# Separate stack buffers for the first batch, and the second batch's queries, keys and maxima moved within the pipeline's fill

## The edit

- While the pipeline fills, batch 0 uses stacks of its own: `q_first` in the memory of `gT_lo`, `k_first` in that of `h3_parts` and `gates`, which later phases need. The feed-forward weights, which were loaded into `gates` before their split, are loaded into the memory of `q_st` instead; both splits end before batch 1's stacks are written there.
- fill0 ends with the values of batch 0. A new phase, fill0b, holds the maxima of batch 0 (stage M), with the first norm of batch 1 and its queries before them, and its keys after the first eleven.
- fill1 begins with the stacks of batch 1. Its maxima come two by two between the attention steps of batch 0 from step 6 on; the values of batch 1 come at the end.
- The 30 transfers of the remaining weights are issued by GpSimd instead of SyncE, after the maxima of batch 0 have been turned.
- VectorE fills `k_first` with ones at the start.

```diff
-        q_st = sb("q_st", [P, NP, T], f32r)
+        q_st, q_stage = sb_over("q_st", [P, NP, T], f32r, "q_stage", [P, NP, T], f32)
-        h3_parts, gates = sb_over("h3_parts", [P, 2, NF, T], f32r, "gates", [P, 4, NF, T], f32)
+        h3_parts, gates = sb_over("h3_parts", [P, 4, NF, T], f32r, "gates", [P, 4, NF, T], f32)
-        ff_f32 = gates[:, :, :, :].rearrange("p (w k) f t -> p w (k f t)", w=2)
+        q_first, k_first = gT_lo, h3_parts[:, :, :, :].rearrange("p k f t -> p (k f) t")
+        ff_f32 = q_stage[:, :, :].rearrange("p (w k) t -> p w (k t)", w=2)
...
-            + attend(15, 18) + steps_of("Pstack1 Pload_rest Btable_gelu Pv.0 Bln3T Pv.1 Bff1.0"))
+            + attend(15, 18) + steps_of("Pstack1 Btable_gelu Pv.0 Bln3T Pv.1 Bff1.0"))
...
-        ORDERS = {"fill1": (
-            steps_of("Pload_p Aload_ctx Aload_x") + attend(0, 3) + steps_of("Pln1_stat.0 Pln1_stat.1 Pln1_stat.2 Pln1_stat.3 Pln1_rstd") + attend(3, 4)
-            + steps_of("Pln1_norm") + attend(4, 6) + steps_of("Pln1T Pq") + attend(6, 7) + steps_of("Pk") + attend(7, 8)
-            + steps_of("Pstack0") + attend(8, 18) + steps_of("Pstack1 Aprepare.1 Pv.0 Pv.1") + maxes(0, NMAX)
-            + steps_of("Psplit Pnegm Abias_a Aready ActxT Ak2 Av2"))}
+        ORDERS = {"fill0": steps_of("Pln1_stat.0 Pln1_stat.1 Pln1_stat.2 Pln1_stat.3 Pln1_rstd Pln1_norm Pln1T Pload_p Pq Pk Pstack0 Pstack1 Pv.0 Pv.1"),
+                  "fill0b": (
+            steps_of("Pln1_stat.0 Pln1_stat.1 Pln1_stat.2 Pln1_stat.3 Pln1_rstd Pload_rest Pln1_norm Pln1T Pprepare.0 Pq") + first_maxes(0, 11)
+            + steps_of("Pk") + first_maxes(11, NMAX) + steps_of("Msplit Mnegm Pprepare.1")),
+                  "fill1": (
+            steps_of("Pstack0 Pstack1 Aload_ctx Aload_x") + attend(0, 6) + maxes(0, 2) + attend(6, 7) + maxes(2, 4)
+            + attend(7, 8) + maxes(4, 6) + attend(8, 9) + maxes(6, 8) + attend(9, 10) + maxes(8, 10) + attend(10, 11) + maxes(10, 12) + attend(11, 12) + maxes(12, 14)
+            + attend(12, 13) + maxes(14, 16) + attend(13, 14) + maxes(16, 18) + attend(14, 15) + maxes(18, 20) + attend(15, 16) + maxes(20, 22) + steps_of("Psplit Pnegm Aprepare.1 Aready Abias_a") + attend(16, 18)
+            + steps_of("ActxT Ak2 Pv.0 Pv.1 Av2"))}
...
             def load_p(b, _):
-                if now.phase == "fill0":
+                if now.phase == "fill0b":
                     return
-
-                sp.wait_ge(S["h1"], n("h1", b, 0))
-                sp.dma_start(x_ln[:, :, :], x_v[b[0] + b[1]]).then_inc(S["x_in"], 16)
+                ahead = now.phase == "fill0"
+                sp.wait_ge(S["h1"], n("h1", b, NF * ahead))
+                sp.dma_start(x_ln[:, :, :], x_v[b[0] + b[1] + ahead]).then_inc(S["x_in"], 16)
...
             def parts_out(b, name, dram):
 
+                if now.phase == "fill0b":
+
+                    for half in range(2):
+                        sp.wait_ge(S[f"{name}_stacked{half}"], n(f"{name}_stacked{half}", b, 0))
...
-                    if now.phase != "fill0":
+                    if now.phase == "fill1":
+                        sp.wait_ge(prepared, 4)
+                    elif now.phase != "fill0":
                         sp.wait_ge(S["exp_done"], n("exp_done", b, (half - 1) * len(ST_UNITS) // 2))
-                    stack(b, "q", half, d_q, Q_SLOTS, q_st)
-                    stack(b, "k", half, d_k, K_SLOTS, k_st)
+                    stack(b, "q", half, d_q, Q_SLOTS, q_first if now.phase == "fill0" else q_st)
+                    stack(b, "k", half, d_k, K_SLOTS, k_first if now.phase == "fill0" else k_st)
...
+            def load(dst, src):
+                loads[w_in] += 16
+                pool.dma_start(dst, src).then_inc(w_in, 16)
+
+            def load_rest(b, _):
+
+                if now.phase != "fill0b":
+                    return
+
+                pool.wait_ge(S["nmT_done"], 1)
+                for row, v in ((bproj_sa_row, l0_bproj_sa), (bproj_ca_row, l0_bproj_ca), (bff2_row, l0_bff2),
+                               (btok_row, l1_b_proj), (gout_row, l1_g_out), (bout_row, l1_beta_out)):
+                    load(row[:, :], v.rearrange("(a n) -> a n", a=1).broadcast_to((P, D)))
...
             dve.memset(k_st[:, :, :].bitcast(f32), 1.0).then_inc(consts_dve, 1)
+            dve.memset(k_first[:, :, :].bitcast(f32), 1.0).then_inc(consts_dve, 1)
...
             def prepare(b, w):
-                if now.phase != ("fill0", "fill1")[w]:
+                if now.phase == "fill1":
+                    dve.wait_ge(w_in, N_LOAD)
+                    dve.tensor_scalar(w_n[:, 0:NF, :], w_n[:, 0:NF, :], 0.5, None, ALU.mult).then_inc(prepared, 1)
+                if now.phase != "fill0b":
                     return
...
             def scores(b, u):
+                q, k = (q_first, k_first) if now.phase == "fill0b" else (q_st, k_st)
...
             def scores_T(b, st):
+                q, k = (q_first, k_first) if now.phase == "fill1" else (q_st, k_st)
```

More of the change, by code:

```diff
@@ L203, in maxes, with first_maxes @@
             return [("P", "max", u) for u in range(lo, hi)]
+        def first_maxes(lo, hi):
+            return [("M", "max", u) for u in range(lo, hi)]
         ORDER = (
@@ L231, in build @@
         ORDER += steps_of("Aready Bn.0 Bn.1 Abias_a")
-        ORDERS = {"fill1": (
-            steps_of("Pload_p Aload_ctx Aload_x") + attend(0, 3) + steps_of("Pln1_stat.0 Pln1_stat.1 Pln1_stat.2 Pln1_stat.3 Pln1_rstd") + attend(3, 4)
-            + steps_of("Pln1_norm") + attend(4, 6) + steps_of("Pln1T Pq") + attend(6, 7) + steps_of("Pk") + attend(7, 8)
-            + steps_of("Pstack0") + attend(8, 18) + steps_of("Pstack1 Aprepare.1 Pv.0 Pv.1") + maxes(0, NMAX)
-            + steps_of("Psplit Pnegm Abias_a Aready ActxT Ak2 Av2"))}
-        AHEAD = {"P": 3, "A": 2, "B": 1, "F": 0}
-        PHASES = {"fill0": (-3, "P"), "fill1": (-2, "AP"), "fill2": (-1, "BAP"), "loop": (0, "FBAP"),
+        ORDERS = {"fill0": steps_of("Pln1_stat.0 Pln1_stat.1 Pln1_stat.2 Pln1_stat.3 Pln1_rstd Pln1_norm Pln1T Pload_p Pq Pk Pstack0 Pstack1 Pv.0 Pv.1"),
[7 more added lines that the diff above has]
+            + steps_of("ActxT Ak2 Pv.0 Pv.1 Av2"))}
+        AHEAD = {"P": 3, "M": 2, "A": 2, "B": 1, "F": 0}
+        PHASES = {"fill0": (-3, "P"), "fill0b": (-2, "MP"), "fill1": (-2, "AP"), "fill2": (-1, "BAP"), "loop": (0, "FBAP"),
                   "drain0": (B - 3, "FBA"), "drain1": (B - 2, "FB"), "drain2": (B - 1, "F")}
@@ L245, in build @@
                   for name, (j, stages) in PHASES.items()}
-        BEFORE = {"fill0": [], "fill1": ["fill0"], "fill2": ["fill1"], "loop": ["fill2", "loop"],
+        BEFORE = {"fill0": [], "fill0b": ["fill0"], "fill1": ["fill0b"], "fill2": ["fill1"], "loop": ["fill2", "loop"],
                   "drain0": ["loop"], "drain1": ["drain0"], "drain2": ["drain1"]}
@@ L380, in free @@
                         phase = BEFORE[phase][0]
-                    stage, name, _ = LAST.get((phase, ring, k), (None, None, 0))
+                    stage, name, c = LAST.get((phase, ring, k), (None, None, 0))
                     if name is not None and name not in names:
                         names.append(name)
-                        if now.phase != "loop" and now.batch(stage)[1] <= 0:
-                            continue
-                        pe.wait_ge(S[name], n(name, now.batch(stage), 0))
+                        if "loop" in (now.phase, phase):
+                            pe.wait_ge(S[name], n(name, now.batch(stage), 0))
+                        else:
+                            pe.wait_ge(S[name], n(name, (0, PHASES[phase][0] + AHEAD[stage]), c))
             return TILES[ring][k]
@@ L400, in full @@
             else:
-                j = PHASES[now.phase][0]
-                ahead = sum(FILLS.get((phase, ring, k), 0) for phase, (at, _) in PHASES.items()
-                            if at < j and phase != "loop")
+                j, order = PHASES[now.phase][0], list(PHASES)
+                ahead = sum(FILLS.get((phase, ring, k), 0) for phase in order[:order.index(now.phase)]
+                            if phase != "loop")
                 name = f"{ring}_full{k}"
@@ L438, in build @@
         consts_dve = es.enter_context(nc.semaphore("consts_dve"))
-        N_ZERO, N_CONST, N_CONST_DVE, N_PREPARED = 7, 3, 6, 5
+        N_ZERO, N_CONST, N_CONST_DVE, N_PREPARED = 7, 3, 7, 5
         N_FIRST = 16 * (len(COLS) + 2)
@@ L449, in _, with load @@
         def _(sp):
-            loads = {first_in: 0, w_in: 0}
-            def load(dst, src, arrived=w_in):
+            loads = {first_in: 0}
+            def load(dst, src, arrived):
                 loads[arrived] += 16
@@ L465, in _ @@
                              w.rearrange("(f p) n -> p f n", p=P)).then_inc(ff_in, 16)
-            def load_rest(b, _):
-                if now.phase != "fill0":
[L470 to L486, removed]
             now = Now()
             def load_p(b, _):
-                if now.phase == "fill0":
```

(40 more changed lines are left out.)

## The program it belongs to

```python
# layer 0, per batch, x: [512, 256], H = 16 heads of 16
h = layer_norm(x, g1, b1)
q, k, v = split(h @ Wqkv)
x = x + softmax(causal(q k^T / 4)) v @ Wproj_sa + bproj_sa
x = x + cross_attention(layer_norm(x, g2, b2), ctx)      # 64 rows of context, 192 features
x = x + gelu(layer_norm(x, g3, b3) @ Wff1 + bff1) @ Wff2 + bff2
# layer 1: tokens from ctx, softmax routing, gates u and r, candidate, last norm
out = ln((1 - u) * x + u * cand)
```

## Baseline

| what | value |
|---|---|
| median of three runs | 2331.57 us |
| the profiled execution's own time | 2333.65 us |
| its span | 2331.9 us |
| TensorE busy (x14788) | 2174.1 us, 93% |
| VectorE busy | 1420.3 us, 61% |
| ScalarE busy | 1000.8 us, 43% |
| GpSimd busy | 347.9 us, 15% |

### Profiler output for the unedited kernel

The page is one execution under the profiler, slowest core; times in us unless marked ns, Lnnn a source line. Parts: engine busy times, 40 slices in busy tenths (PEclk is TensorE's granted clock), DMA queues, the critical chain, the costliest instruction groups (busy, mean ns, idle before and its releaser), DMA issues.

```text
span 2331.9 us, 37008 instructions
## 1 busy us (share of the span) xinstructions
PE 2174.1 (93%) x14788; PEld 1312.8 (56%) x14788; DVE 1420.3 (61%) x2828; ACT 1000.8 (43%) x1683; POOL 347.9 (15%) x463
## 2 busy tenths in 40 slices
PE   4889999999999999999999999999999999999876
PEld 2355647565564756556474655657556565746453
DVE  4465657566575756657575666757566675755443
ACT  1425354453535445353543525354462534445232
POOL 1000021201102020120202012020200202020211
PEclk8679999999999999999999999999999999999888
DMA  7413012030301303020120302113020211200000
GB/s 170 128 39 91 10 41 81 22 91 22 96 14 40 82 22 91 22 91 19 40 82 22 91 22 83 27 40 74 31 91 22 76 34 40 73 22 1 10 10 9
DMA packets 82475, 120.72 MB, mean 52 GB/s; under 512 B 15360, under 2 KB 38080, under 8 KB 82304
## 3 DMA queue, kind: packets, MB, share of 16 engines
q1 hardware_dynamic: 80000, 109.96, 16.9%
q0 software_dynamic: 2304, 8.39, 1.0%
HBM read 75.32 MB, written 41.94 MB: 50 GB/s over the span
## 4 chain that ended last, share of the span: by engine, by line
PE 84%; DVE 7%; ACT 6%; issue 1%; SPq 1%; POOL 1%; DMA 0%; DVEq 0%; ACTq 0%; POOLq 0%
PE bank L1306 11%; PE bank L1069 8%; PE acc L1187 7%; PE wide L1170 6%; PE bank L1239 5%; PE bank L1226 5%; PE wide L1124 4%; PE bank L1057 4%; PE bank L1254 3%; PE wide L1198 3%; PE bank L1244 3%; PE bank L1258 3%; PE bank L1255 3%; PE bank L1214 3%; PE acc L1306 3%; PE bank L1145 2%
## 5 line engine op out<-in xcount | busy, mean ns | idle before, releaser
L728 ACT ACTIVATE probs<-wide 128x1024 f32<-128x1024 f32 (+3 forms) x512 | 334.8, 704 | 302.2 <-PE wide L1175 300.3
L892 DVE TENSOR_REDUCE negm<-wide 128x2 f32<-128x768 f32 (+3 forms) x352 | 383.1, 1120 | 18.8 <-PE wide L1132 16.9
L615 POOL TENSOR_TENSOR rstd<-ve,neg_half 128x4 f32<-128x4 f32 x96 | 97.5, 1016 | 1911.2 <-DVE ve L849 1911.2
L1124 PE MATMUL wide<-k_st,q_st 48*128 48x128 f32 (+3 forms) x1024 | 185.8, 408 | 19.6 <-DMA k_st<-d_k 10.0
L1170 PE MATMUL wide<-q_st,k_st 50*128 50x512 f32 (+3 forms) x1024 | 190.4, 406 | 11.6 <-ACT probs L728 6.2
L1187 PE MATMUL acc<-probs,v_sa 128*32 128x512 f32 (+3 forms) x2048 | 192.7, 449 | 3.5 <-DVE weighed_sb L923 3.4
L1170 PEld LDWEIGHTS wide<-q_st,k_st 50*128 50x128 f32 x1024 | 97.7, 187 | 149.1 <-issue 76.9
L1124 PEld LDWEIGHTS wide<-k_st,q_st 48*128 48x128 f32 x1024 | 92.4, 197 | 107.2 <-issue 67.5
L1254 PE MATMUL bank<-wff_hi,gT_hi 128*128 128x256 f32 x512 | 149.2, 291 | 0.0
L1255 PE MATMUL bank<-wff_lo,gT_hi 128*128 128x256 f32 x512 | 142.9, 279 | 0.0
L1258 PE MATMUL bank<-wff_hi,gT_lo 128*128 128x256 f32 x512 | 142.8, 279 | 0.0
(11 more groups left out here) (165 smaller groups left out, 4154.0 us busy)
## 6 DMA issues: line engine op xcount, KB each, us to landing
q_st<-d_q SPq DMA_DIRECT2D x192, 128.0 KB, 3.3
k_st<-d_k SPq DMA_DIRECT2D x192, 128.0 KB, 3.4
d_q<-parts SPq DMA_DIRECT2D x64, 256.0 KB, 2.0
d_k<-parts SPq DMA_DIRECT2D x64, 256.0 KB, 2.0
x_ln<-in_x_dram SPq DMA_DIRECT2D x16, 512.0 KB, 4.2
xs<-in_x_dram SPq DMA_DIRECT2D x16, 512.0 KB, 3.9
out_dram<-gates POOLq DMA_DIRECT2D x16, 512.0 KB, 3.4
gates<-in_L_xattn_Wff_dram SPq DMA_DIRECT2D x2, 1024.0 KB, 6.7
```

What stands on the lines that cost most here:

```text
L728: act.activation(probs[:, st % 2, 2 * pr:2 * pr + 2, kb * P:T], ps[:, :, 0:T - kb * P], ACT.Exp, scale=ATT_SCALE).then_inc(S["exp_done"], 1)
L892: dve.tensor_reduce(negm[:, qb, h:h + 2 * per].rearrange("p (m e) -> p e m", e=2), ps[:, :, 0:per * w].rearrange("p a (h w) -> p a h w", w ...
L1124: pe.matmul(ps[:, e, at:at + w], q_st[64 * e:64 * e + SA_K, m, qb * P:qb * P + P], k_st[64 * e:64 * e + SA_K, m, 0:w], start=(i < 2), stop ...
```

## A guess before measuring

VectorE was taken to bound both stretches of maxima in the fill. 41 us off, 18.8, 4, 5 and 3 us back left about 11 us gained, plus 4 from the clock: about 15 us faster, 2317 us, range 2308 to 2328.

## On the chip

New time over old: 1.0044, so close to no change.

The changed kernel takes 2343.08 us, the median of six runs (2341.53 to 2346.36); the kernel before took 2331.93 us beside it (six runs). The ratio is 1.0044, with a 95% interval of 1.0034 to 1.0054. The profiled execution took 2341.53 us, with a span of 2339.8 us, against 2331.9 us before.

A forecast was written before the change was run, and what follows sets the result against it.

The forecast's parts named there:

- The way to a loss that the prediction named: End of first filling phase: 30 GpSimd transfers at 3 us each, weights 90 us later, stall about 29 us, 2346 us; slower 0.08.
- the second batch's projections: Inside the first batch's attention: projections with their transposes leave it, some 12 us off.
- its maxima as a stretch of their own: First filling phase, 126.05 to 151.03 us: the second batch's VectorE-bound maxima spread between attention steps, 25 us stretch goes.
- what lay between: Just ahead of the second maxima: second weight split and the values, 4.55 us, goes or moves.
- the maxima's matmuls: Between the first batch's attention steps: the second maxima's matmuls come back, 18.8 us at mostly full clock.
- waits: Among interleaved scores and maxima: some 4 us come back, since both share two wide buffers.
- a longer stretch of first maxima: First batch's maxima, paced by VectorE: 5 us of key projection lengthens them; their start should not move.
- the values: Behind the first batch's attention: the second batch's values come back, 3 us.
- A clock already high in the second phase: Start of the second filling phase: a clock already high there should give 4 us more.
- bound by VectorE: Both stretches of maxima in the fill: 23.77 and 23.58 us of VectorE work, TensorE granted only 0.50 and 0.56.

## Review

### Why the prediction was wrong

The prediction was 2317 us, 15 us less than before; the change took 2343.08 us, 11 us more. The way to a loss that the prediction named, weights that arrive too late because GpSimd needs 3 us to issue each, was priced at 2346 us. That is near the measured time by luck: the weights were not late.

**The main cause of the slowdown is a collision of transfers.** The 30 weight transfers, moved to GpSimd, run from 77 us on, beside the first batch's four rows of maxima and the second batch's 24 stack transfers. The stacks landed in 12.6 and 13.5 us instead of some 3.3, the attention started 3.8 us later than it could (a wait of 8.9 us for the rows instead of 5.15), and TensorE then stood still for 5.4 us until the second batch's keys were there. With one wait changed, so that the weights start when the first stacks have landed (near 51 us), both losses went, the stacks landed in 3.2 and 3.5 us, and the kernel took 2334.14 us, 1.0006 of before (0.9997 to 1.0016): 8.9 of the 11 us.

The step that failed was to look at the move of the weights only as a matter of when they arrive. They arrived before they were needed: GpSimd issued each of them in 0.5 to 0.8 us, not 3, and was through at 93.7 us, not near 166. What they did to the transfers beside them was put at nothing; it was 9.2 us of waits. The Trainium skill says in "DMA: Bandwidth & Descriptors", section "Issuing engines are not separate DMA queues", that transfers started by different engines run on the same 16 DMA engines and interleave. The trace agrees: a DMA share of 1.00 in 85 to 99 us, and 12.6 us to land instead of 3.2.

**Why nothing was gained without the collision.** With the weights early, the second filling phase starts 1.5 us earlier than before (157.02 against 158.57 us) and ends 2.3 us earlier (295.10 against 297.38); 11 and 15 were predicted. The prediction took the second batch's projections (12 us), its maxima as a stretch of their own (25 us) and what lay between (4.55 us) off the first filling phase, 41.5 us, and added back the maxima's matmuls (18.8 us, "at mostly full clock"), waits (4 us), a longer stretch of first maxima (5 us) and the values (3 us). Term by term, in the kernel with early weights:

- The first batch's maxima, with the key projection among them: predicted 5 us more, measured 4.7 (they start 0.8 us later, where no delay was expected, and take 31.0 us instead of 27.1). About right.
- From the attention's start to the end of the second maxima: predicted 75.0 - 41.5 + 18.8 + 4 = 56 us, measured 61.2 (80.74 to 141.95). The term that was mis-sized is the attention itself, priced at 45.5 - 12 = 33 us. With the maxima taken out of it again, it took 41.0 us: of the 12 us booked as a saving, at most 4.5 came.
- The rest of the phase, with the values moved there: predicted 3 us more, measured 7.5 (15.1 against 7.5). The values took 6.2 us, at the low clock for the most part, and the last two attention steps had moved there too.
- A clock already high in the second phase: predicted 4 us less, measured 0.7 less (138.1 against 138.8 us). The clock was at 1.00 when the phase started, as predicted, but fell to a mean of 0.64 at 164 to 168 us. In the changed kernel, with the weights late, it fell to a mean of 0.57 from 172 to 184 us, and the phase grew by 2.2 us.

**The reason for the mis-sized attention is the granted clock.** "Mostly full clock" was taken over from a stretch that had it because of the work that the change took away. Before, the clock stood at 0.50 (1.2 GHz) over the first attention steps, rose inside the query projection, and the 17 us behind the projections, nearly all attention, ran at 1.00 (2.4 GHz). Without the projections, and with the maxima in one piece behind it, 41 us of attention, TensorE busy for 40.5 of them, ran at 0.50. When unused projections were put back in the same place, 10.0 us of extra matmuls, the clock rose inside the first, four steps took 6.6 us instead of 10.1, and the stretch grew by only 0.5 us. So projections in that place come nearly free, and taking them out could not save 12 us.

The Trainium skill describes the clock in "TensorE: Matmul & The Clock Gate", Part 1, as throttled by default and released by activity. The rise inside the projections agrees with that; 41 us of attention at 0.50, with TensorE busy for 40.5 of them, does not fit it as it stands, and the measurement decides.

The low clock also bears on how little it gave to interleave, that is, to put the maxima two by two between the attention steps. The stretch of maxima was read as bound by VectorE, with TensorE's share to be hidden. But at 0.50 TensorE is busy for 19.8 of the 25.6 us of the maxima by themselves, and for 40.5 of the attention's 41.0: 60.2 us together, and the interleaved stretch took 61.2, at a mean clock of 0.58. Where the clock was low, TensorE had next to nothing idle to be filled (with early weights it was busy for 11.5 of 12 us at 110 to 122 us). Where it was high, the alternation through the two shared buffers left gaps (busy for 7.6 of 10 us at 100 to 110 us), and the clock fell again. Interleaving is still worth having: with the weights early, taking it out made the kernel slower, 2338.98 us against 2334.14. The unused projections did not pay in it: 2342.34 us with them.

What stays open:

- What raises the clock is not settled. In the interleaved order it rose for some 10 us with no projection there; in the attention by itself it did not, in either of the two profiled kernels without projections. With the maxima in one piece and the weights late, three of ten runs had a mean clock of 0.967 or more and took 2328.3 to 2333.05 us; where in them the clock was higher is not shown, as only one slower run was profiled.
- Whether the stacks were held up because GpSimd issued the weights, or only because of the bytes beside them, was not separated: no run issued them from SyncE at that time.
- How the kernel would do with the clock held high through the whole fill was not tried.
- The stretch from the end of the loop on, which the change doesn't touch, took between 257.8 and 262.6 us from one profiled run to the next, at a mean clock of 0.86 to 0.90. It was 257.8 us before the change and 262.6 with early weights, so that the 2.3 us gained in the fill don't show in the spans of these two runs (2331.9 and 2332.8 us). So single times within 5 us say little.

### What to carry to other kernels

Before work is moved out of a stretch, look at what the granted clock does inside that stretch: work that comes before a rise of the clock can pay for itself (10.0 us of unused matmuls cost 0.5 us here in the attention by itself, but did not pay among the maxima), and matmul times read behind it hold only as long as it stays. A transfer that is moved to an idle queue still meets the transfers of the other queues, so ask what lands in the microseconds after its new start, not only whether it arrives in time. And read "bound by VectorE" together with TensorE's busy time at its present clock: a stretch at 0.50 with TensorE busy for 19.8 of 25.6 us has little room for more.

### What the runs showed of the hardware

- A busy TensorE is not always granted the high clock: 41 us of score and weighing matmuls (48 or 50 rows, or 32 columns), busy for 40.5 us, ran at 0.50, while with projections (128 rows by 128 columns, f32) put in the same place the clock rose to 1.00 within 6.3 us. This is not a rule of shapes: among alternating scores and maxima of the same small shapes, the clock rose to 1.00 for some 10 us without a projection.
- The time of one kernel varies with its granted clock: with the maxima behind the attention and late weights, ten runs took 2328.3 to 2346.13 us, at mean clocks of 0.971 to 0.958.
- Transfers issued by GpSimd slow those of SyncE that run at the same time: the 128 KB stacks landed in 12.6 and 13.5 us beside the 30 weight transfers, and in 3.2 and 3.5 us without them.
